# Reordering the first two half images of a fused non-local attention block

**Trace summary.** How to read it: one execution, slowest core, us unless ns; L and a number is a source line. 1 busy time by engine, 2 the same in 40 slices (tenths; PEclk the granted TensorE clock), 3 DMA queues, 4 the chain that set the end, 5 groups by cost and what they waited for, 6 DMA issues and landing times.

```text
span 2107.2 us, 41473 instructions
## 1 busy us (share of the span) xinstructions
PE 2084.7 (99%) x14030; PEld 1900.6 (90%) x14030; DVE 1562.8 (74%) x2620; ACT 1294.2 (61%) x2228; POOL 1372.8 (65%) x833
## 2 busy tenths in 40 slices
PE   8899999999999999999999999999999999999997
PEld 7799999999999999999999999999999999999997
DVE  8786776876777867767767778777678677787765
ACT  5566565665666665666656656656666556566553
POOL 4676666776667766666766667666667666676653
PEclk9999999999999999999999999999999999999999
DMA  6556556555566565566564665555665656655535
GB/s 220 176 179 208 170 205 219 189 189 200 169 210 236 166 204 172 196 219 200 180 210 164 210 229 171 203 179 184 219 211 177 209 168 200 229 174 204 184 117 180
DMA packets 212904, 407.22 MB, mean 193 GB/s; under 512 B 12688, under 2 KB 15760, under 8 KB 212880
## 3 DMA queue, kind: packets, MB, share of 16 engines
q1 hardware_dynamic: 212736, 406.90, 57.5%
q10 hardware_dynamic: 144, 0.01, 0.0%
HBM read 272.64 MB, written 134.22 MB: 193 GB/s over the span
## 4 chain that ended last, share of the span: by engine, by line
PE 94%; DVE 3%; POOL 1%; issue 1%; DMA 1%; ACT 1%; DVEq 0%; SPq 0%; ACTq 0%
PE bank L800 94%; DVE pt_raw L633 1%; DMA x<-x 1%; DVE x_top L651 0%; DVE x_bot L651 0%; POOL x_split_lo L520 0%; POOL att_f L533 0%; DVE g_lo L597 0%; POOL att_lo L538 0%; DVE x_split_lo L682 0%; ACT probs L432 0%; PE bank L807 0%; DVE att_f L664 0%; DVE q_lo L611 0%; POOL pt_lo L530 0%
## 5 line engine op out<-in xcount | busy, mean ns | idle before, releaser
L520 POOL TENSOR_TENSOR x_split_lo<-x,x_split_hi 128x1024 fp32r<-128x1024 f32 x254 | 612.6, 2418 | 265.0 <-ACT x_split_hi L335 260.2
L800 PE MATMUL bank<-att_hi,z_hi 128*128 128x256 f32 x1792 | 496.3, 277 | 7.8 <-DVE x_bot L651 4.9
L800 PE MATMUL bank<-att_lo,z_hi 128*128 128x256 f32 x1792 | 495.3, 276 | 0.0
L800 PE MATMUL bank<-att_hi,z_lo 128*128 128x256 f32 x1792 | 495.2, 276 | 0.0
L633 DVE STREAM_TRANSPOSE pt_raw<-probs 32x256 f32<-32x256 f32 x1024 | 446.2, 436 | 18.0 <-ACT probs L432 1.5
L800 PE MATMUL bank<-x_split_hi,theta_hi 128*128 128x512 f32 x1024 | 406.8, 397 | 3.2 <-POOL x_split_lo L520 1.7
L800 PE MATMUL bank<-x_split_lo,theta_hi 128*128 128x512 f32 x1024 | 404.1, 395 | 0.0
L800 PE MATMUL bank<-x_split_hi,theta_lo 128*128 128x512 f32 x1024 | 403.3, 394 | 0.0
L651 DVE TENSOR_TENSOR x_top<-bank,x_top 128x512 f32<-128x512 f32 x512 | 334.5, 687 | 83.1 <-PE bank L800 76.3
L538 POOL TENSOR_TENSOR att_lo<-att_f,att_hi 128x512 fp32r<-128x512 f32 (+1 forms) x192 | 282.9, 1480 | 173.8 <-ACT att_hi L374 173.8
L335 ACT ACTIVATE x_split_hi<-x 128x1024 fp32r<-128x1024 f32 x256 | 270.8, 1058 | 151.6 <-PE bank L800 146.1
(11 more groups left out here) (70 smaller groups left out, 4108.5 us busy)
## 6 DMA issues: line engine op xcount, KB each, us to landing
x<-x SPq DMA_DIRECT2D x256, 512.0 KB, 3.9
x_top<-x SPq DMA_DIRECT2D x128, 512.0 KB, 7.1
x_bot<-x SPq DMA_DIRECT2D x128, 512.0 KB, 5.5
out<-x_top SPq DMA_DIRECT2D x128, 512.0 KB, 3.6
out<-x_bot SPq DMA_DIRECT2D x128, 512.0 KB, 6.7
x_top<-theta_wt SPq DMA_DIRECT2D x4, 256.0 KB, 6.6
x_top<-g_wt SPq DMA_DIRECT2D x4, 256.0 KB, 6.3
x_bot<-z_wt SPq DMA_DIRECT2D x4, 256.0 KB, 6.8
```

What stands on the lines that cost most here:

```text
L520: nc.gpsimd.tensor_tensor(flat(lo), flat(x_chunk(s, c)), raw(flat(hi)), ALU.subtract).then_inc(x_ready, 1)
L800: last = nc.tensor.matmul(dst, stationary(a), moving(b), start=start and n == 0, stop=stop and n == len(PRODUCTS) - 1, skip_group_check=re ...
```

**Timings so far.**

| what | value |
| --- | --- |
| time, median of 3 runs (lowest to highest) | 2109.35 us (2108.34 to 2110.97) |
| profiled execution: its own time / its span | 2108.98 us / 2107.2 us |
| busy: PE, PEld | 2084.7 us (99%), 1900.6 us (90%) |
| busy: DVE, ACT, POOL | 1562.8 us (74%), 1294.2 us (61%), 1372.8 us (65%) |
| PE busy in 0:10, 10:20, 20:30, 30:40, 40:50 | 8.01, 9.27, 8.41, 9.91, 8.46 us |
| PE busy in 50:60, 60:70, 70:80, 80:90, 90:100 | 10.00, 9.35, 8.87, 7.02, 9.08 us |
| PE busy in 100:110, 110:120, 120:130, 130:140 | 10.00 us in each |
| granted TensorE clock, whole run | 0.999 of full |

**Reference program.**

```python
q = jnp.einsum('bchw,dc->bdhw', x, theta_w) + theta_b[None, :, None, None]
xpool = _maxpool2(x)                      # 2 x 2 maximum, 1024 -> 256 positions
k = jnp.einsum('bchw,dc->bdhw', xpool, phi_w) + phi_b[None, :, None, None]
v = jnp.einsum('bchw,dc->bdhw', xpool, g_w) + g_b[None, :, None, None]
qk = jnp.einsum('bdn,bdm->bnm', q, k) * hp ** (-0.5)
p = jax.nn.softmax(qk, axis=-1)
vp = jnp.einsum('bdm,bnm->bdn', v, p)
out = jnp.einsum('bdhw,cd->bchw', vp, z_w) + z_b[None, :, None, None]
return out + x
```

**Change tried.** Only orders in the prologue and in steps 0 and 1 change, and four counts of matmuls on zeros. Loads: theta piece 0, x piece 0, the other three theta pieces, then x pieces 1 to 3; phi; all of the second half's x; and g only then. The low part of x piece 0 goes from GpSimd to VectorE, those of the second half's pieces 0 and 1 from VectorE to GpSimd, ahead of GpSimd's low part of the first pooled half. VectorE computes phi_bias first, and half of g's low parts ahead of k's. ScalarE makes k's high part before the last two sums of z. In step 0 ScalarE does the exponentials of half 1 before it copies the attention of half 0, then normalizes half 1 and makes the high parts of the groups 1 and 2 of the attention, which were in step 1; VectorE takes the maxima of half 1 before pooling ahead and inverts the sums after it; GpSimd makes the low parts of groups 1 and 2 before that of the pooled part. VectorE's order of step 1 is new. The matmuls on zeros go from 56, 14, 16 and 32 to 52, 0, 0 and 12.

```diff
--- before.py
+++ after.py
@@ -279,17 +279,18 @@
                     sp.dma_start(out_v[image_of(turn, s), s % 2, :, TB + 2 * j:TB + 2 * j + 2, :], x_bot[:, 2 * j:2 * j + 2, :]).then_inc(
                         bot_stored[j], 16)
 
-            for c in range(CH):
-                load_weights(THETA, c)
+            load_weights(THETA, 0)
+            load_x(0, 0, 0)
+            for p in range(1, PIECES):
+                load_weights(THETA, p)
+            for c in range(1, CH):
                 load_x(0, 0, c)
             for p in range(PIECES):
                 load_weights(PHI, p)
-            load_x(0, 1, 0)
-            load_x(0, 1, 1)
+            for c in range(CH):
+                load_x(0, 1, c)
             for p in range(PIECES):
                 load_weights(G, p)
-            load_x(0, 1, 2)
-            load_x(0, 1, 3)
             for p in range(PIECES):
                 sp.dma_start(x_bot[:, p, :], z_dram[p // 2, p % 2]).then_inc(z_loaded[p], 16)
             for c in range(CH):
@@ -393,8 +394,11 @@
             def hi_z(i, source, scale=1.0):
                 nc.scalar.activation(zw[HI][:, i, :], source, ACT.Copy, scale=scale).then_inc(z_hi, 1)
 
-            for c in range(CH):
-                hi_weights(THETA, c)
+            hi_weights(THETA, 0)
+            hi_x(0, 0, 0)
+            for p in range(1, PIECES):
+                hi_weights(THETA, p)
+            for c in range(1, CH):
                 hi_x(0, 0, c)
             for p in range(PIECES):
                 hi_weights(PHI, p)
@@ -412,11 +416,14 @@
                 act.wait_ge(z_loaded[p], 16)
                 hi_z(i, x_bot[:, p, :], -1.0 if i == A22N else 1.0)
             hi_x(0, 2, 0)
-            for n, i in enumerate((S1, S3, S2, S4)):
+            for n, i in enumerate((S1, S3)):
                 act.wait_ge(z_sum, n + 1)
                 hi_z(i, z_sums(n))
             act.wait_ge(phi_bias_ready, 1)
             hi_k(0)
+            for n, i in ((2, S2), (3, S4)):
+                act.wait_ge(z_sum, n + 1)
+                hi_z(i, z_sums(n))
             hi_x(0, 2, 1)
 
             def exps(turn, s):
@@ -444,9 +451,13 @@
                 bias_top(turn, s)
                 hi_pt(turn, s)
                 hi_x(turn, s + 2, 3)
+                exps(turn, s + 1)
                 act.wait_ge(z_ready, 7)
                 copy_att(turn, s)
                 hi_att(turn, s, 0)
+                normalize(turn, s + 1)
+                hi_att(turn, s, 1)
+                hi_att(turn, s, 2)
                 hi_pooled(turn, s + 2, pooled[:, :, :])
 
             def step_even(turn, s):
@@ -475,10 +486,11 @@
 
             def step_odd(turn, s):
                 more, next_x = exists(turn, s, 1), exists(turn, s, 2)
-                exps(turn, s)
-                hi_att(turn, s - 1, 1)
-                normalize(turn, s)
-                hi_att(turn, s - 1, 2)
+                if begun(turn, s, 2):
+                    exps(turn, s)
+                    hi_att(turn, s - 1, 1)
+                    normalize(turn, s)
+                    hi_att(turn, s - 1, 2)
                 if next_x:
                     hi_x(turn, s + 2, 0)
                 if next_x:
@@ -549,10 +561,12 @@
                 difference(T4, T2, B21)
                 difference(T3, B22, B12)
 
-            for c in range(CH):
+            pool.wait_ge(x_ready, 1)
+            for c in range(1, CH):
                 lo_x(0, 0, c)
+            lo_x(0, 1, 0)
+            lo_x(0, 1, 1)
             lo_pooled(0, 0)
-            pool.wait_ge(x_ready, CH + 2)
             lo_x(0, 1, 2)
             lo_x(0, 1, 3)
             lo_x(0, 2, 0)
@@ -563,14 +577,17 @@
                 lo_pt(turn, s)
                 lo_x(turn, s + 2, 3)
                 blocks(turn, s)
+                lo_att(turn, s, 1)
+                lo_att(turn, s, 2)
                 lo_pooled(turn, s + 2)
 
             def step(turn, s):
                 if not begun(turn, s, 1):
                     return step_first(turn, s)
                 next_x = exists(turn, s, 2)
-                lo_att(turn, s - 1, 1)
-                lo_att(turn, s - 1, 2)
+                if begun(turn, s, 2):
+                    lo_att(turn, s - 1, 1)
+                    lo_att(turn, s - 1, 2)
                 if next_x:
                     lo_x(turn, s + 2, 0)
                     lo_x(turn, s + 2, 1)
@@ -674,36 +691,32 @@
                     nc.vector.scalar_tensor_tensor(out=zw[LO][:, i, :], in0=source, scalar=-1.0 if i == A22N else 1.0,
                                                    in1=raw(zw[HI][:, i, :]), op0=ALU.mult, op1=ALU.subtract).then_inc(z_ready, 1)
 
-            def lo_x(c):
-
-                dve.wait_ge(x_hi, CH + c + 1)
-                dve.wait_ge(x_ready, CH + c)
-                hi, lo = x_split(1, c)
-                nc.vector.tensor_tensor(flat(lo), flat(x_chunk(1, c)), raw(flat(hi)), ALU.subtract).then_inc(x_ready, 1)
-
             nc.vector.memset(still[:, :], 0.0).then_inc(still_ready, 1)
+            dve.wait_ge(bias_loaded, 16)
+            nc.vector.tensor_scalar(phi_bias[:, :], bias[:, PH_B:PH_B + DT], SCALE, None,
+                                    ALU.mult).then_inc(phi_bias_ready, 1)
+            lo_weights(THETA, 0)
+            dve.wait_ge(x_hi, 1)
+            nc.vector.tensor_tensor(flat(x_split(0, 0)[LO]), flat(x_chunk(0, 0)), raw(flat(x_split(0, 0)[HI])),
+                                    ALU.subtract).then_inc(x_ready, 1)
+            for p in range(1, PIECES):
+                lo_weights(THETA, p)
             for c in range(CH):
-                lo_weights(THETA, c)
                 max_pool(0, 0, c, pooled)
-            max_pool(0, 1, 0, pt_raw)
-            max_pool(0, 1, 1, pt_raw)
-            lo_x(0)
             for p in range(PIECES):
                 lo_weights(PHI, p)
-            lo_x(1)
-            max_pool(0, 1, 2, pt_raw)
-            max_pool(0, 1, 3, pt_raw)
+            for c in range(CH):
+                max_pool(0, 1, c, pt_raw)
             dve.wait_ge(xp_hi, 2)
             nc.vector.tensor_tensor(xp[LO][:, :, MH:], pt_raw[:, :, :].rearrange("p a (b n) -> p (a b) n", n=MH),
                                     raw(xp[HI][:, :, MH:]), ALU.subtract).then_inc(xp_ready, 1)
-            dve.wait_ge(bias_loaded, 16)
-            nc.vector.tensor_scalar(phi_bias[:, :], bias[:, PH_B:PH_B + DT], SCALE, None,
-                                    ALU.mult).then_inc(phi_bias_ready, 1)
             lo_q(0, 0)
             sum_z()
+            for p in range(PIECES // 2):
+                lo_weights(G, p)
             dve.wait_ge(phi_bias_ready, 1)
             lo_k(0)
-            for p in range(PIECES):
+            for p in range(PIECES // 2, PIECES):
                 lo_weights(G, p)
 
             def max_scores(turn, s):
@@ -734,8 +747,10 @@
                 transpose_probs(turn, s, 2)
                 transpose_probs(turn, s, 3)
                 lo_z((5, 6))
+                max_scores(turn, s + 1)
                 for c in range(CH):
                     pool_ahead(turn, s, c)
+                invert(turn, s + 1)
 
             def step_even(turn, s):
                 max_scores(turn, s)
@@ -759,18 +774,31 @@
                 add(turn, s - 1, C21)
 
             def step_odd(turn, s):
-                max_scores(turn, s)
-                pool_ahead(turn, s, 0)
-                invert(turn, s)
-                pool_ahead(turn, s, 1)
-                add(turn, s - 1, A_TOP)
-                transpose_probs(turn, s, 0)
-                pool_ahead(turn, s, 2)
-                pool_ahead(turn, s, 3)
-                add(turn, s - 1, U_TOP)
-                transpose_probs(turn, s, 1)
-                add(turn, s - 1, C11)
-                add(turn, s - 1, V_BOT)
+                if begun(turn, s, 2):
+                    max_scores(turn, s)
+                    pool_ahead(turn, s, 0)
+                    invert(turn, s)
+                    pool_ahead(turn, s, 1)
+                    add(turn, s - 1, A_TOP)
+                    transpose_probs(turn, s, 0)
+                    pool_ahead(turn, s, 2)
+                    pool_ahead(turn, s, 3)
+                    add(turn, s - 1, U_TOP)
+                    transpose_probs(turn, s, 1)
+                    add(turn, s - 1, C11)
+                    add(turn, s - 1, V_BOT)
+                else:
+                    dve.wait_ge(pt_ready, 1)
+                    transpose_probs(turn, s, 0)
+                    add(turn, s - 1, A_TOP)
+                    transpose_probs(turn, s, 1)
+                    add(turn, s - 1, U_TOP)
+                    add(turn, s - 1, C11)
+                    pool_ahead(turn, s, 0)
+                    pool_ahead(turn, s, 1)
+                    add(turn, s - 1, V_BOT)
+                    pool_ahead(turn, s, 2)
+                    pool_ahead(turn, s, 3)
                 transpose_probs(turn, s, 2)
                 add(turn, s - 1, C22)
                 transpose_probs(turn, s, 3)
```

(6 more changed lines are left out.)

**After the run.** Run time stayed within half a per cent, down by 0.15%.

| | before | after |
| --- | --- | --- |
| time, median (lowest to highest, runs) | 2109.15 us (2108.34 to 2111.68, 22) | 2106.51 us (2104.95 to 2107.68, 22) |
| span of the profiled execution | 2107.2 us | 2104.4 us |
| PE busy; granted clock, whole run | 2084.7 us; 0.999 | 2082.4 us; 0.997 |
| first projection starts | 10.73 us | 8.82 us |
| first project_k starts / takes | 31.61 / 5.99 us | 32.41 / 7.48 us |

The kernel is 2.64 us faster, 0.15%; the ratio is 0.9985 (0.9979 to 0.9992). The last row says where the difference lies: all of it has been made when the attention of half 1 starts, and from then on the two kernels take the same time.

What follows compares the result with a forecast made beforehand. The prediction took TensorE's work from about 92 us as fixed, so only earlier idle stretches and matmuls on zeros could move. P4's start from 90.92 to about 85.5 us gave 2109.35 - 5.4 = about 2104; predicted 2103.9 us, range 2100.0 to 2107.3.

Steps and rivals of the forecast that it cites:

- TensorE is busy without a gap from 92 us on, so what is won earlier stays.: From about 92 us TensorE's work is fixed; any microsecond by which step 1 ends earlier should stay until the end.
- At the start little is won; the second half's projections end about 2 us sooner.: Prologue: first projection starts about 1.3 us sooner, GpSimd's low parts end as before; second half's projections end about 2 us sooner.
- VectorE's low parts of phi meet a busy GpSimd.: Prologue: phi's low parts wait once at each operation for GpSimd, delaying the pooled part and so k; no size given.
- The scores of half 0 start at about the old time; 1.5 to 2 us won at the value projection, 2.3 us at the attention of half 0.: Half 0: scores at the old time or slightly sooner; 1.5 to 2 us won at value projection, about 2.3 at attention.
- P4 of step 1, a block product of the output projection, starts at about 85.5 us.: Step 1: following VectorE's new order, P4 starts at about 85.5 us instead of 90.92 us.
- So 5.4 us are won.: Whole kernel: the gain following from P4's earlier start, 5.4 us, taken off 2109.35 to give about 2104 us.
- The way to the other side: Removed matmuls on zeros become a 5 us pooled-part wait, clock halves, new step 1 wait: 2111 us; slower given 0.04.

**Why the prediction was right, and where it fell short.**

The prediction said 2103.9 us, in a range of 2100.0 to 2107.3, with faster by over 0.2% as the likeliest outcome (0.64). Measured were 2106.51 us, against 2109.15 us before (ratio 0.9985, 0.9979 to 0.9992). The direction was right and the time lies in the range, but of 5.4 us forecast 2.64 came, and 0.15% lies within 0.2%, the outcome that had been given 0.32. The main cause of the gain: the reordered prologue and steps let the attention of the second half image start at 95.34 us instead of 98.17 us, and the 2009 us behind it did not change. What kept it from being larger: GpSimd's low part of that half's probabilities was ready at 95.24 us, only 1.54 us sooner than before, while TensorE, at half clock behind a new idle stretch, reached the same point at the same time.

- **"TensorE is busy without a gap from 92 us on, so what is won earlier stays."** Right. In all eight kernels profiled (not counting the one execution that ran at a low clock throughout), from the start of the second half's attention to the end of the span passed 2009.02 to 2009.17 us.
- **At the start little is won; the second half's projections end about 2 us sooner.** The first part is right: the first projection started at 8.82 instead of 10.73 us (1.3 us sooner was forecast, 1.91 came), but the second x piece came later, and GpSimd's low parts of the first half ended at 19.23 us, as forecast. The second part did not show in the profile of the changed kernel (30.00 us instead of 29.99), because the first half's projection ahead of it ran at a granted clock of 0.50 from about 15.7 to 19.1 us. In three variants with the same prologue orders and no such fall, those projections ended at 28.08 to 28.33 us. Neither case changed the result much, since TensorE then waited for the pooled part, until 32.41 us here and until 32.06 to 32.32 us there.
- **VectorE's low parts of phi meet a busy GpSimd.** Right. They took 10.5 us instead of 2.5 us: 2.05 us the first, 2.9 us each of the others, beside GpSimd operations of 2.6 us on average. This is what one expects where the two engines cannot be at work on such operations at once; the Trainium skill, "SBUF — State Buffer", section "SBUF: two separate sides", says that they share a pair of ports under an exclusive lock that an operation holds for its whole length. By that rule, the trace agrees.
- **The scores of half 0 start at about the old time; 1.5 to 2 us won at the value projection, 2.3 us at the attention of half 0.** Near. Measured: 42.52 instead of 42.23 us, then 1.44 us and 1.68 us won. Part of what is missing is the half clock in the first project_k, the projection of k from the pooled x (7.48 instead of 5.99 us). With matmuls on zeros filling the wait ahead of it, it took 5.99 us, the scores started at 40.98 us, and the kernel took 2105.23 us, 4.25 us under the kernel before on its chip and 1.28 us under the changed kernel.
- **P4 of step 1, a block product of the output projection, starts at about 85.5 us.** Measured 86.52 us, from 90.92 us. One microsecond is missing: 0.6 us had been missing since the attention of half 0, and x's lower half (issued at 68.85 us, landed at 78.09 us) held back ScalarE's bias by 3.58 us and with it one of VectorE's sums by 0.55 us. The forecast had no term for this transfer.
- **"So 5.4 us are won."** This is the step that failed. The 5.4 us were counted at P4 (90.92 less 85.5) and carried to the end, but P4 is followed by project_k and the attention of half 1, and that attention needs another operand. In the kernel before, the probabilities' low part was ready 1.39 us ahead of it (96.78 against 98.17 us), so its start could move by about 1.3 us before this operand had to move as well. It did move by 1.54 us, and 1.54 + 1.39 - 0.10 = 2.83 us is what the start moved by. The transposes that it is made from ended 4.4 us sooner (88.79 instead of 93.19 us), but in the program orders of ScalarE and GpSimd x pieces stood ahead of the probabilities, and their high parts came late because ScalarE had waited 3.08 us for VectorE's pooling. On TensorE's side P4 took 2.18 instead of 1.65 us and project_k 6.92 instead of 5.93 us at the lower clock, for which the sum had no term either.
- **The way to the other side: a wait for the pooled part in place of the removed matmuls on zeros, a halved clock, 2111 us.** The mechanism happened and its size did not. The wait was 2.41 us, not 5 (3.98 and 3.99 us in two variants where TensorE reached it sooner), and the clock fell to 0.50 behind it and again behind the 3.92 us ahead of P4, while both stretches stood at 1.00 in the kernel before. The first fall cost time, the second was hidden. The Trainium skill, "TensorE: Matmul & The Clock Gate", section "What's actually happening", gives two states, half and full, and says that the level is set by how busy the engine has been. The 2 us stretches inside a slow period show 0.50 and those outside 1.00, so the trace of the changed kernel agrees. One execution of a variant showed 0.56 to 0.65 in its stretches, which is neither; there the measurement decides.

The second fall was hidden, as the traces show when one cause at a time is taken away; the times agree within their spread, of about 1 us between two medians. With matmuls on zeros ahead of P4 the clock stayed at 1.00 and project_k took 5.91 instead of 6.92 us, but TensorE then idled 1.45 us until the low part came, and the kernel took 2106.4 us (22 executions; the two sets of 11 gave 2106.6 and 2105.85), where it took 2106.5 without them. With the probabilities put ahead of the last x piece alone, the low part was ready at 92.81 us, but project_k at half clock (7.19 us) held the attention until 96.17 us in the execution profiled; the kernel took 2105.75 us. With both, the attention started at 93.58 us and the kernel took 2104.80 us, 1.7 us less than the changed kernel. The two halves of the change, run alone, brought 1.9 and 2.0 us, and 2.64 us together. The prologue alone moved everything, the low part too (94.73 us), by 2.0 to 2.1 us. The steps alone moved P4 by 3.39 us but the low part by only 0.53 us (96.25 us), and the attention started 0.10 us behind it. Why the low part moved by 1.54 us together and not by the sum of 2.58 us was not settled; in the changed kernel ScalarE waited 3.58 us for x's lower half, and with the prologue alone it did not. How much of the execution-to-execution spread of 2.7 us comes from where the clock falls was not settled.

**What to carry to other kernels.**

Count a gain where the steady part of the kernel begins, and at that point list every operand of the first operation with the time at which it is ready: each operand lets it start sooner only by what that operand itself moves plus the slack that it had, and the smallest of these sums is the gain that stays. When a change takes matmuls on zeros out or gathers two short waits into a long one, read the granted clock of the stretch behind it. When a late operand is found, follow it back through every engine that has a part in it, since the one that makes it last may itself have waited. A fix that brings nothing alone may be one of two waits that lie side by side, so try it together with the other before it is dropped.

**What the runs showed of the hardware.**

- Behind idle stretches of 2.41 and 3.92 us TensorE's granted clock fell from 1.00 to 0.50 in the changed kernel (0.69, 0.50 and 0.96 in the 2 us stretches from 32 us, 0.84, 0.50 and 0.80 in those from 86 us), while in the kernel before two idle stretches of 2.39 and 1.52 us with 1.6 us of matmuls between them left it at 1.00. The two falls made the project_k behind them 1.49 and 0.99 us longer.
- Behind the wait in the first projection, whose length varies with the transfers, the clock was 0.50 in 16:18 in the changed kernel and in two of its variants (waits of 2.36, 2.36 and 2.11 us), and stayed at 1.00 in three kernels with the same prologue orders (waits of 1.42, 1.70 and 1.62 us).
- Four VectorE operations of 0.6 us, issued one behind the other beside a busy GpSimd, did not run as a group: they took 2.05, 2.87, 2.90 and 2.88 us, 10.5 us in all, beside GpSimd operations of 2.6 us on average, about one GpSimd operation to each.
- One execution of a kernel, out of all that were made, ran at a granted clock of 0.56 to 0.65 from start to end and took 3023.86 us instead of 2106.6. The low clock stood already in 10:12, well ahead of the edit of that kernel; its cause was not looked for.
